# Double early banks, earlier filter split and another store queue in the forward transforms of a two-layer kernel

## The chip, the cores and the metric

The kernel runs on one core of one Trainium2 chip. The metric is the device time of one launch in microseconds. Of several launches the median is given. TensorE (PE) multiplies matrices, VectorE (DVE), ScalarE (ACT) and GpSimd (POOL) work on elements, SyncE (SP) issues most transfers. Each engine runs its own instruction list in order and waits on semaphores for the others.

## The reference

The input is four images of 56 x 56 tokens with 128 channels. Two layers follow. Each adds a mixing step and a token step to a running sum `x`, and each step works on a layer-normalised copy:

```python
x = x + _L0_conv_ref(_ln_c(x), ...)     # 7 x 7 neighbourhood attention, 4 heads
t = t + _L0_ffn_ref(_ln_t(t), ...)      # spectral filters over the 3136 tokens
x = x + _L1_conv_ref(_ln_c(x), ...)     # sums over rows and columns, three linear maps
t = t + _L1_ffn_ref(_ln_t(t), ...)      # batch norm, then a recurrence of 3136 steps
```

The second line is the one that matters here. It convolves every channel over time with 16 filters `phi` (and with their sign-alternated forms), multiplies by matrices `M_plus` and `M_minus`, adds a short autoregressive part with `M_u`, and does so for four experts over the first 1, 1/2, 1/4 and 1/8 of the tokens, of which a gate takes a weighted sum. In the reference the convolution is done with Fourier transforms.

## The kernel before, in words

The spectral step has four stages. A layer norm (`norm(1)`) leaves the tokens in `N`. Then come the **forward transforms**, the stage that the diff touches: 17 transforms `r` = 0 to 16. Transform 0 takes the 16 x 4 filters (`phi_t`), transforms 1 to 16 take one unit each, a phase of time and an image (`n` = `r` - 1; four phases `LPH` by four images `B`). After them a **chunk loop** of 49 chunks of 16 frequencies each multiplies filters, matrices and transformed units (`form`, `apply`), and an inverse stage follows.

One unit goes through the engines in this way. PE turns the unit's tokens (`turn_tokens`, 8 transposes into two PSUM banks), ACT copies them to `xt` (`keep_tokens`). PE multiplies them with `table` (`transform`, L744): first the late half (p = 2, 3, into banks 2 and 3), then the early half (p = 0, 1, into banks 0 and 1), 8 matmuls each. ACT copies the late half to `part1` (`keep_part`), DVE adds and subtracts the two halves (`halve`, L1249 to L1253) into one of two `halves` buffers, POOL unfolds them (`unfold`, L460 to L466) into one of two `u_f` buffers, and POOL stores that to `u_d` in DRAM (L474). PE's early half of transform `r` waits until `halve` of `r` - 1 is done. `part1` is single. `halve` of `r` also waits for POOL's `unfold` of `r` - 2, and `unfold` for the store that last used its `u_f` buffer.

Between the units DVE has other work, written into its loop by hand:

```python
for n in range(LPH * B):
    halve(n + 1, C)
    ...
    if n == 4:
        scales()
        split(m_a[:, :], ...)
    if n == 5:
        split(m_acc[:, 1, :], ...)
        split(mu_sum[:, :, :], ...).then_inc(m_split, 1)
    if n == 6:
        split_filters()
    if n >= 10:
        turn_matrices(n - 10)
```

`sum_experts` and `largest` come ahead of these (n up to 2). `scales` waits for a small table that goes through DRAM (L316, L318). `split` writes a tensor as two half-precision parts. After `m_split` SP stores the split matrices to `m_split_d` in DRAM (12 transfers, L323, L325), waits for them, and loads them back as `m_rows` (7 transfers, L330, L331). Then SP copies the split filters `v16` and `ar_v` into `V_st` (25 transfers, L339, L342, L346). `turn_matrices` (DVE, six times L1316) and two copies on ACT (L1017) wait for all 7 and all 25 and turn `m_rows` into `M_st`.

The chunk loop needs `M_st`, the chunk's filter columns `V_c`, which POOL cuts from `V_st` (`cut_filters`, L481), and the chunk's windows `E`, which POOL makes (`windows`, L489 to L503) from `u_in`, which SP loads from `u_d` (`load_chunk`, L350, L352). SP loads the first chunks after all 16 stores. POOL cuts the first filters after its last unit. PE forms chunk 0 (`form(0, 0, k)`, L766, L771), then goes round the loop: blocks of `form` of the next chunk and of `apply` (L788) of this one. `windows(c)` signals `u_used`, for which the first `apply` of a chunk waits. Banks 6 and 7 take the products in the loop, banks 0 to 5 the formed blocks. Much of the memory is shared: `u_in` and `turned` lie over `u_f`, `G` over `m_rows`, `N`, `table` and `halves`, `V_c` over `mu_sum` and `mu16`.

## Time and profile before

| what | value |
|---|---|
| median of 3 runs | 3732.16 us (3722.77 to 3735.62) |
| profiled execution | 3730.22 us, its span 3728.4 us |
| granted TensorE clock, mean | 0.967 of full speed |
| PE, busy | 3287.7 us (88%) |
| DVE, busy | 1518.4 us (41%) |
| ACT, busy | 1568.7 us (42%) |
| POOL, busy | 623.3 us (17%) |
| forward transforms | from 813.9 us to the first `apply` at 992.1 us |

The span runs from the first to the last instruction of one profiled execution, and all starts are counted from its beginning. Busy times are shares of that span. A wait is the idle time of an engine just before an instruction, put down to what ended last.

### The profile page before, as it was taken

How to read it: one execution, taken by the hardware profiler on the slowest of the kernel's cores; microseconds unless marked ns; L12 is line 12 of the kernel's file. 1: busy time of each engine (PE TensorE's matmuls, PEld its weight loads, DVE VectorE, ACT ScalarE, POOL GpSimd, SP SyncE). 2: the span in 40 equal slices, each digit the busy share in tenths (PEclk: the TensorE clock that was granted, in tenths of full speed). 3: DMA queues.
4: the chain of work that ended last, by engine and by line, in shares of the span. 5: the costliest groups of instructions: out<-in, count | busy, mean ns of one | idle time of the engine just before them, and what ended most of it. 6: DMA issues, size and time to landing. Idle time of an engine off the chain costs nothing.

```text
span 3728.4 us, 165852 instructions
## 1 busy us (share of the span) xinstructions
PE 3287.7 (88%) x68813; PEld 1796.9 (48%) x68813; DVE 1518.4 (41%) x3464; ACT 1568.7 (42%) x5664; POOL 623.3 (17%) x754
## 2 busy tenths in 40 slices
PE   5999999987799999978767888888888888888888
PEld 3455555534588888868323333333333333333333
DVE  5767676686677777759884000000000000000000
ACT  3566575632466666632214333333333333333333
POOL 1011010125644444433020000000000000000000
PEclk8999999998799999988988999999999999999999
DMA  5000000035222222244000000000000000000000
GB/s 98 6 19 2 19 2 19 2 123 157 75 41 42 43 42 42 42 111 133 0 0 1 4 4 4 4 4 4 4 4 4 4 4 4 4 4 4 4 4 5
DMA packets 191635, 101.59 MB, mean 27 GB/s; under 512 B 127793, under 2 KB 179445, under 8 KB 189119
## 3 DMA queue, kind: packets, MB, share of 16 engines
q1 hardware_dynamic: 188584, 85.96, 9.8%
q0 software_dynamic: 2896, 13.64, 1.0%
q8 instruction: 89, 1.46, 0.2%
q14 instruction: 66, 0.53, 0.0%
HBM read 56.67 MB, written 42.14 MB: 27 GB/s over the span
## 4 chain that ended last, share of the span: by engine, by line
PE 29%; ACT 15%; issue 6%; DVE 3%; DVEq 0%; ACTq 0%; POOL 0%; POOLq 0%
PE bank L874 24%; ACT WORK L1080 14%; PE bank L580 1%; PE bank L858 1%; PE bank L866 1%; PE bank L595 1%; DVE N L1147 1%; PE bank L851 0%; DVE sums L1405 0%; PE bank L586 0%; DVE sums L1404 0%; DVE X L1421 0%; ACT A L1069 0%; DVE N L1158 0%; PE bank L840 0%
## 5 line engine op out<-in xcount | busy, mean ns | idle before, releaser
L883 PE MATMUL bank<-spread_w 128*32 128x512 f16 x11656 | 1157.4, 377 | 0.0
L874 PEld LDWEIGHTS bank<-WORK,WT 128*32 128x32 f32 x25088 | 494.7, 108 | 1121.2 <-ACT WORK L1080 1118.2
L1080 ACT ACTIVATE WORK<-bank 128x4 f32<-128x4 f32 x3136 | 542.9, 173 | 1156.8 <-PE bank L874 1156.8
L874 PE MATMUL bank<-WORK,WT 128*32 128x4 f32 x25088 | 769.9, 183 | 185.3 <-ACT WORK L1080 10.6
L1451 DVE COPY WORK<-bank 112x128 f32<-112x128 f32 x112 | 32.6, 291 | 1623.2 <-PE bank L866 1623.2
L1351 DVE COPY G<-bank 128x512 f32<-128x512 f32 x784 | 495.8, 684 | 164.3 <-PE bank L766 99.1
L1028 ACT COPY G<-bank 128x512 f32<-128x512 f32 x784 | 418.8, 594 | 231.2 <-PE bank L766 148.8
L788 PE MATMUL bank<-G,E 128*32 128x128 f32 x12544 | 407.8, 277 | 4.1 <-issue 4.0
L883 PEld LDWEIGHTS bank<-spread_w 128*32 128x32 f16 x11656 | 347.6, 99 | 0.0
L538 POOL TENSOR_TENSOR WORK<-X,WORK 128x112 f32<-128x112 f32 x112 | 53.4, 477 | 1758.9 <-ACT WORK L1080 1758.9
L788 PEld LDWEIGHTS bank<-G,E 128*32 128x32 f32 x12544 | 328.9, 110 | 25.3 <-issue 5.3
L766 PE MATMUL bank<-V_c,M_st 54*128 54x64 f16 x9408 | 183.2, 192 | 15.7 <-POOL V_c L481 14.6
L766 PEld LDWEIGHTS bank<-V_c,M_st 54*128 54x128 f16 x9408 | 159.8, 95 | 56.0 <-issue 55.1
L450 POOL TENSOR_TENSOR WORK<-A,unit 128x280 f32<-128x280 f32 x112 | 73.0, 653 | 603.6 <-PE bank L643 390.9
L636 PE MATMUL bank<-A 32*112 32x280 f32 x896 | 164.6, 445 | 6.8
L1226 DVE COPY WORK<-bank 120x448 f32<-120x448 f32 x224 | 130.3, 619 | 65.5 <-PE bank L658 64.3
L953 ACT ACTIVATE WORK<-WORK 112x280 f32<-112x280 f32 x224 | 116.5, 521 | 39.2 <-DVE WORK L1198 39.2
L953 ACT ACTIVATE A<-A,WORK 112x280 f32<-112x280 f32 x224 | 116.4, 521 | 38.5 <-DVE WORK L1198 38.5
L595 PE MATMUL bank<-SIDE,spread_w 128*128 128x448 f32 x224 | 105.6, 600 | 30.3 <-DVE SIDE L1152 28.5
L821 PE MATMUL bank<-untable,y_w 98*128 98x196 f32 x512 | 101.0, 363 | 35.1 <-DVE y_w L1382 34.7
L744 PE MATMUL bank<-table,xt 98*128 98x392 f32 x256 | 100.3, 546 | 33.3 <-DVE halves L1253 33.3
L922 ACT ACTIVATE SIDE<-N 128x448 f32 (+1 forms) x112 | 61.2, 577 | 146.3 <-DVE N L1147 146.1
(209 smaller groups left out, 3532.9 us busy)
## 6 DMA issues: line engine op xcount, KB each, us to landing
u_freq_d<-u_f POOLq DMA_DIRECT2D x16, 784.0 KB, 4.5
u_in<-u_freq_d SPq DMA_DIRECT2D x49, 256.0 KB, 3.0
y_freq_d<-y_out SPq DMA_DIRECT2D x196, 64.0 KB, 1.6
y_in<-y_freq_d SPq DMA_DIRECT2D x16, 784.0 KB
out_dram<-WORK SPq DMA_DIRECT2D x448, 14.0 KB
A<-in_x_dram SPq DMA_DIRECT2D x4, 1568.0 KB, 19.8
x_parked_d<-X SPq DMA_DIRECT2D x4, 1568.0 KB, 5.9
X<-x_parked_d SPq DMA_DIRECT2D x4, 1568.0 KB, 11.2
```

Of the source, the lines that this page charges most:

```text
L595: pe.matmul(bank[5 + u % 3][:, 0:CH], spread_w[:, u, :], S2[:, 1, :], start=True, stop=True).then_inc(ln_spread, 1)
L636: pe.matmul(bank[i % 3][0:TP, 0:NK], qT[p, t, :], kpad[p, r0:r0 + KR, c0:c0 + KC], start=True, stop=True).then_inc(qk_mm, 1)
L766: mm = pe.matmul(bank[3 * par + LANE[k]][:, 2 * PART * x:2 * PART * (x + 1)], M_st[rows, E_BLOCK * k + x, :], V_c[s][rows, par].rearrange( ...
L788: mm = pe.matmul(bank[6 + s][32 * j:32 * j + 32, g * C:(g + 1) * C], left.rearrange("p m b n -> p (m b n)"), G[s][:, l % 2 * 2 + l // 2, 4 ...
L821: mm = pe.matmul(bank[2 * (n % 2) + h][:, (p % 2) * QUART:(p % 2 + 1) * QUART], y_w[:, n % 2, p, r, c * C:(c + 1) * C], untable[:, c, p, r ...
L874: mm = pe.matmul(bank[s][o:o + C // 4, B * t:B * t + B], WT[:, WV_R, o:o + C // 4], prev, start=False, stop=True, skip_group_check=True)
L883: pe.matmul(bank[6][o:o + C // 4, :], filler[:, o:o + C // 4], filler[:, 0:512], start=True, stop=True, skip_group_check=True)
L953: last = act.activation(logits[s][:, h, :], logits[s][:, h, :], ACT.Exp, bias=aneg[:, 4 * s + h:4 * s + h + 1], accum_out=aden[:, q % 2, t ...
L1028: act.copy(o[:, :, E_BLOCK * k:E_BLOCK * k + n], bank[LANE[k]][:, :].rearrange("p (e n) -> p n e", e=n)).then_inc(g_kept_a, 1)
L1080: act.activation(ys[:, s, B * t:B * t + B], bank[s][:, B * t:B * t + B], ACT.Sigmoid).then_inc(y_ready, 1)
L1226: dve.tensor_copy(probsT[0:120, s, c, :], bank[3 + c][0:120, 0:CH]).then_inc(p_kept_v, 1)
L1351: dve.tensor_copy(o[:, :, E_BLOCK * k + at:E_BLOCK * k + at + n], bank[3 + LANE[k]][:, :].rearrange("p (e n) -> p n e", e=n)).then_inc(g_k ...
```

## The change

It does four things, all between `norm(1)` and the chunk loop.

1. The early half of a transform goes alternately to banks 6, 7 (even `r`) and 0, 1 (odd `r`), so PE waits for `halve` of `r` - 2. The transposes have banks 4 and 5 alone and wait for the unit before to be copied out. PE gets waits on `halved`, `p1_kept` and `xt_kept` ahead of chunk 0, and on `u_made` ahead of the loop.
2. DVE's order: `split_filters` at n = 4, `m_a` at n = 5, `m_acc` and `mu` at n = 6, and the six `turn_matrices` at n = 11, 12, 13, 14 (two) and 15. ACT's two turning copies move from n = 12, 14 to n = 13, 15.
3. The 25 filter transfers into `V_st` leave SP's queue and go to ACT's, behind `keep_part` of n = 6 to 9, in bursts of 4, 8, 4 and 9.
4. POOL cuts the filters of chunks 0 and 1 ahead of the last unit. The last unit's first quarter is stored on its own, right after it is made, and SP's loads of chunks 0 and 1 wait for that and for the other units; the rest of the last unit is stored after it, and `windows` and SP's loop wait for it.

```diff
+EARLY = (6, 0)
...
-            sp.wait_ge(v_split, 1)
-            for par in range(2):
-                for j, h in enumerate((0, 1, 0)):
-                    row = 64 * par + (K + 2) * j
...
-            for s in range(2):
-                sp.wait_ge(u_stored[s], 8 * LPH * B)
+            sp.wait_ge(u_stored[0], 8 * LPH * B)
+            sp.wait_ge(u_stored[1], 8 * LPH * B - 16)
+            sp.wait_ge(u_first, 16)
             load_chunk(0, 0)
             load_chunk(1, 1)
+            sp.wait_ge(u_stored[1], 8 * LPH * B)
...
-                pool.tensor_tensor(quarter[0].rearrange("p j r -> p r j"), a, c, ALU.add)
+                first = pool.tensor_tensor(quarter[0].rearrange("p j r -> p r j"), a, c, ALU.add)
+                if r == LPH * B:
+                    first.then_inc(u_quarter, 1)
+                    pool.wait_ge(u_quarter, 1)
+                    pool.dma_start(u_d.ap()[LPH - 1, B - 1][:, 0:2 * QUART],
+                                   quarter[0].rearrange("p j r -> p (j r)")).then_inc(u_first, 16)
...
+                if n == LPH * B - 1:
+                    pool.wait_ge(v_stacked, 16 * 25)
+                    pool.wait_ge(m_split, 1)
+                    for s in range(2):
+                        cut_filters(s, s)
                 unfold(n + 1, C, u_f[:, n % 2])
+                at = 2 * QUART if n == LPH * B - 1 else 0
...
-            pool.wait_ge(v_stacked, 16 * 25)
+            pool.wait_ge(u_stored[1], 8 * LPH * B)
             for s in range(2):
-                cut_filters(s, s)
                 windows(s, s)
...
-                    if n >= 2:
-                        pe.wait_ge(xt_kept, 2 * n - 3 + h)
-                    o = bank[4 + 2 * (n % 2) + h]
+                    if n >= 1:
+                        pe.wait_ge(xt_kept, 2 * n - 1 + h)
+                    o = bank[4 + h]
...
-                    if r and not h:
-                        pe.wait_ge(halved, r)
+                    if r >= 2 and not h:
+                        pe.wait_ge(halved, r - 1)
                     for p in (2 * h, 2 * h + 1):
+                        o = bank[p if h else EARLY[r % 2] + p]
...
+            pe.wait_ge(halved, LPH * B)
+            pe.wait_ge(p1_kept, LPH * B + 1)
+            pe.wait_ge(xt_kept, 2 * LPH * B)
             for k in range(E_BLOCKS):
                 form(0, 0, k)
+            pe.wait_ge(u_made, LPH * B + 1)
...
+            def stack_filters(part):
+
+                act.wait_ge(v_split, 1)
+                rows = [(par, j, h) for par in range(2) for j, h in enumerate((0, 1, 0))][part * 3 // 2:(part + 1) * 3 // 2]
+                for par, j, h in rows:
+                    row = 64 * par + (K + 2) * j
+                    for l2 in range(2):
+                        l = 2 * l2 + par
+                        act.dma_start(V_st[row:row + K, l2].rearrange("k f r -> k (f r)"),
+                                      v16[K * l:K * l + K, h].rearrange("k f r -> k (f r)")).then_inc(v_stacked, 16)
...
-                if n in (12, 14):
+                if 6 <= n < 10:
+                    stack_filters(n - 6)
+                if n in (13, 15):
...
                 if n == 4:
                     scales()
+                    split_filters()
+                if n == 5:
                     split(m_a[:, :], [m16[:, 0, h, :] for h in range(2)], nrm[:, 11:12])
-                if n == 5:
+                if n == 6:
                     split(m_acc[:, 1, :], [m16[:, 1, h, :] for h in range(2)], nrm[:, 11:12])
                     split(mu_sum[:, :, :], [mu16[:, h] for h in range(2)], nrm[:, 11:12]).then_inc(m_split, 1)
-                if n == 6:
-                    split_filters()
-                if n >= 10:
-                    turn_matrices(n - 10)
+                for m in {11: (0,), 12: (1,), 13: (2,), 14: (3, 4), 15: (5,)}.get(n, ()):
+                    turn_matrices(m)
```

## Rows read from the trace of the kernel before

**Rows 1.** Table by stage: stretch, its length, busy time of each engine, granted clock, DMA:

```profile
813.90:922.20 108.30, 94.52 (x328) 55.50 (x328) 81.23 (x100) 26.35 (x54) 64.43 (x79) 0.91 0.50 158
922.20:941.80 19.60, 0.04 (x2) 0.01 (x1) 4.31 (x7) 0.00 (x0) 9.81 (x16) 0.55 0.52 158
...
976.70:992.10 15.40, 11.97 (x273) 10.15 (x273) 10.77 (x18) 9.88 (x18) 7.75 (x9) 0.50 0.42 100
...
1020.00:1600.00 580.00, 580.00 (x21096) 509.51 (x21097) 444.43 (x704) 390.76 (x748) 270.19 (x306) 1.00 0.23 42
```

**Rows 2.** Waits, 813 to 993 us: total us, times, longest:

```profile
PE bank L744 <- DVE halves L1253: 33.3, 6, 19.6
...
DVE M_st L1316 <- DMA V_st<-ar_v: 22.4, 1, 22.4
```

**Rows 3.** PE in order of time: start, duration, line, count, idle time before:

```profile
941.79 5.60 PE L744 MATMUL bank<-table,xt 98*128 98x392 f32 x8 [19.56 <-DVE halves L1253]
...
954.57 10.94 PE L744 MATMUL bank<-table,xt 98*128 98x392 f32 x32
...
992.10 2.79 PE L788 MATMUL bank<-G,E 128*32 128x128 f32 x48
```

**Rows 4.** DVE in order of time, from `scales` to the first `turn_matrices`:

```profile
864.74 0.41 DVE L1284 TENSOR_REDUCE nrm<-nrm_top 128x2 f32<-128x256 f32 x1
...
869.39 1.29 DVE L1297 TENSOR_SCALAR m<-m_a,nrm 128x2048 f16<-128x2048 f32 x1
870.72 2.35 DVE L1298 SCALAR_TENSOR_TENSOR m<-m_a,nrm,m 128x2048 f16<-128x2048 f32 x1
...
875.35 1.27 DVE L1297 TENSOR_SCALAR m<-m_acc,nrm 128x2048 f16<-128x2048 f32 x1
...
880.36 0.84 DVE L1298 SCALAR_TENSOR_TENSOR mu<-mu_sum,nrm,mu 128x384 f16<-128x384 f32 x1
...
884.54 6.11 DVE L1298 SCALAR_TENSOR_TENSOR v<-v_f,nrm,v 64x1568 f16<-64x1568 f32 x1
...
890.95 1.20 DVE L1308 COPY ar_v<-ar 1x784 f16<-1x784 f16 x2
...
937.49 1.88 DVE L1316 COPY M_st<-m_rows 118x2048 f16<-118x2048 f16 x1 [22.37 <-DMA V_st<-ar_v]
```

**Rows 5.** SP's queue in order of time: start, time to issue, line, transfers:

```profile
894.22 2.22 SPq L330 DMA_DIRECT2D m_rows<-m_split_d  x6
...
896.88 1.24 SPq L339 DMA_DIRECT2D V_st<-v  x2
...
979.37 0.42 SPq L350 DMA_DIRECT2D u_in<-u_freq_d  x1
```

**Rows 6.** DMA, 894 to 928 us: packets, MB, engine share; issues, us to landing:

```profile
q1 hardware_dynamic: 517, 4.18, 52.7%
q0 software_dynamic: 245, 1.39, 12.7%
...
u_freq_d<-u_f POOLq DMA_DIRECT2D x3, 784.0 KB, 23.8
```

**Rows 7.** DMA, 928 to 938 us: packets, MB, share of 16 engines:

```profile
q1 hardware_dynamic: 453, 0.43, 20.3%
```

**Rows 8.** POOL in order of time, from 884 to 991 us:

```profile
884.65 1.03 POOL L460 TENSOR_TENSOR u_f<-halves 128x392 f32<-128x392 f32 x1
...
964.71 1.03 POOL L460 TENSOR_TENSOR u_f<-halves 128x392 f32<-128x392 f32 x1
...
970.94 1.02 POOL L460 TENSOR_TENSOR u_f<-halves 128x392 f32<-128x392 f32 x1
...
975.57 0.57 POOL L474 DMA_DIRECT2D u_freq_d<-u_f  x1 [0.30 <-POOL u_f L466]
...
984.27 1.00 POOL L489 TENSOR_TENSOR turned<-u_in,twist 128x384 f32<-128x384 f32 x1 [7.69 <-DMA twist<-twist_d]
...
990.05 0.40 POOL L481 TENSOR_TENSOR V_c<-V_st,parity 118x128 f16<-118x128 f16 x1
```

More of the change, by code:

```diff
@@ L467, in unfold @@
                 pool.wait_ge(u_made, r + 1)
-            unfold(0, LPH * K, v_f[:, :, :])
-            for n in range(LPH * B):
-                if n >= 2:
-                    pool.wait_ge(u_stored[n % 2], 16 * (n // 2))
-                unfold(n + 1, C, u_f[:, n % 2])
-                pool.dma_start(u_d.ap()[n // B, n % B], u_f[:, n % 2].rearrange("p f r -> p (f r)")).then_inc(u_stored[n % 2], 16)
             def cut_filters(c, s):
@@ L483, in cut_filters @@
                                    ).then_inc(v_cut_out, 1)
+            unfold(0, LPH * K, v_f[:, :, :])
+            for n in range(LPH * B):
+                if n >= 2:
+                    pool.wait_ge(u_stored[n % 2], 16 * (n // 2))
+                if n == LPH * B - 1:
[3 more added lines that the diff above has]
+                        cut_filters(s, s)
+                unfold(n + 1, C, u_f[:, n % 2])
+                at = 2 * QUART if n == LPH * B - 1 else 0
+                pool.dma_start(u_d.ap()[n // B, n % B][:, at:],
+                               u_f[:, n % 2].rearrange("p f r -> p (f r)")[:, at:]).then_inc(u_stored[n % 2], 16)
             def windows(c, s):
@@ L739, in transform @@
                         pe.wait_ge(p1_kept, r)
-                    if r and not h:
-                        pe.wait_ge(halved, r)
+                    if r >= 2 and not h:
+                        pe.wait_ge(halved, r - 1)
                     for p in (2 * h, 2 * h + 1):
+                        o = bank[p if h else EARLY[r % 2] + p]
                         for c in range(FC):
-                            mm = pe.matmul(bank[p][0:rows, 0:2 * QUART], left(p, c), table[:, p, c].rearrange("i r f -> i (r f)"),
+                            mm = pe.matmul(o[0:rows, 0:2 * QUART], left(p, c), table[:, p, c].rearrange("i r f -> i (r f)"),
                                            start=(c == 0), stop=(c == FC - 1))
@@ L995, in keep_tokens @@
                         act.wait_ge(p0_mm, n)
-                    act.copy(xt[:, n % 2, h].rearrange("i c d -> i (c d)"), bank[4 + 2 * (n % 2) + h][0:FR, :]).then_inc(xt_kept, 1)
+                    act.copy(xt[:, n % 2, h].rearrange("i c d -> i (c d)"), bank[4 + h][0:FR, :]).then_inc(xt_kept, 1)
             def keep_part(r, rows):
@@ L1005, in keep_part @@
                 last.then_inc(p1_kept, 1)
+            def stack_filters(part):
[7 more added lines that the diff above has]
+                                      v16[K * l:K * l + K, h].rearrange("k f r -> k (f r)")).then_inc(v_stacked, 16)
+                    for r, first in ((K, 2), (K + 1, 1 - par)):
+                        act.dma_start(V_st[row + r:row + r + 1].rearrange("k l f r -> k (l f r)"),
+                                      ar_v[32 * h:32 * h + 1, first:first + 2].rearrange("k l f r -> k (l f r)")
+                                      ).then_inc(v_stacked, 16)
+                if part == 3:
+                    act.dma_start(V_st[ROWS:64].rearrange("k l f r -> k (l f r)"),
+                                  ar_v[2:2 + 64 - ROWS, 0:2].rearrange("k l f r -> k (l f r)")).then_inc(v_stacked, 16)
             keep_tokens(0)
@@ L1247, in halve @@
                 o = [halves[r % 2][0:rows, i].rearrange("p r f -> p (r f)") for i in range(5)]
-                early, late = ([x[0:rows, 0:2 * QUART] for x in (bank[0], bank[1])], [part1[0:rows, n, :] for n in range(2)])
+                early, late = ([bank[EARLY[r % 2] + p][0:rows, 0:2 * QUART] for p in range(2)], [part1[0:rows, n, :] for n in range(2)])
                 dve.tensor_tensor(o[0], early[0], late[0], ALU.add)
```

15 lines of the change are left out of this document (2 added, 13 removed).

## The prediction, made before the change was run

> **What bounds the kernel now.** I read the table by stage first, then the waits of the changed stage, then each engine in order of time there, then the DMA queues. The stage by stage table [rows 1] says where a gain can be kept: from 1020 to 1600 us TensorE (PE) is busy in 580 of 580 us, so the chunk loop runs at PE's pace, and the stages after it follow one another. The change touches none of that work. What it can do is let the first `apply` (L788) start earlier than 992.10 [rows 3]; from there every microsecond should go through to the end. So the question is what ends last ahead of 992.10.
>
> The waits between 813 and 993 us [rows 2] offer two answers. PE waits 33.3 us for `halve` (L1253). VectorE (DVE) waits 22.4 us in one place, `turn_matrices` L1316, for a transfer into `V_st`. They are one chain. From 922.2 to 941.8 PE does next to nothing [rows 1]: DVE stands at L1316 until 937.49 [rows 4], the `halve` behind it in DVE's order is late, and PE resumes at 941.79 [rows 3]. The part of the 33.3 us before 922 doesn't set the end: units finished sooner there would only reach the same wait sooner. Behind 937.49 come three and a half transforms (941.79 to 954.57 + 10.94 = 965.51) [rows 3], then GpSimd (POOL), which unfolds the last unit from 970.94 and stores it at 975.57, SP's load at 979.37, and `windows(0)` from 984.27 to 990.05 [rows 5, 8]. Call T the end of DVE's wait (937.49). The first `apply` is now at T + 54.6. The sum has two terms: where T goes, and what replaces the 54.6.
>
> **What holds T.** SP issues the `m_rows` transfers at 894.22, the 25 filter transfers from 896.88 on the same queue [rows 5]. From 894 to 928 that hardware queue moves 4.18 MB [rows 6]; `m_rows` is by its shapes six transfers of 18 rows and one of 10, a row being 16384 two-byte numbers: 3.87 MB. From 928 to 938 it moves the last 0.43 MB, in 453 packets [rows 7]: the filters' rest. So `m_rows` took about 33.5 us, and the filters behind it another 9.5. The change takes the filters out of this queue, and also puts `m_rows` later.
>
> **First term, T.** Ahead of it now comes `split_filters`. `scales` starts at 864.74, at the latest, since the load that it waits for doesn't move, and takes 4.65 us, to 869.39 [rows 4]. `split_filters` costs 8.7 us now, 6.11 of them in one instruction (884.54); POOL was unfolding then (884.65) [rows 8]. In its new place POOL has finished its unit, so I take that instruction at 2.35 x 1568/2048 = 1.80, the one before at 1.29 x 1568/2048 = 1.0, and the rest at 1.5 (890.65 to 892.15) [rows 4]: 4.3, at 873.7. Then a `halve` (937.49 + 1.9 to 941.7: 2.35), the split of `m_a` beside an unfold (as `m_acc`'s from 875.35, some 4.25; 3.6 alone), another `halve`, and the split of `m_acc` and `mu` (875.35 to 881.20: 5.85) [rows 4]: `m_split` at 888.5, 7.3 us later than now. SP's twelve stores and their landing take 13.0 us (881.20 to 894.22) [rows 4, 5]: 901.5. `m_rows` without the filters behind it, 33.5: T = 935.0, that is 2.5 us earlier than now. Bounds: `m_rows` by its share of the bytes of that stretch, 3.87 of 4.18 + 1.39 MB [rows 6], is 23.3 us, T = 925; as long as everything took together, 43.3 us, T = 945.
>
> The row at 884.54 is where a rule is to be weighed. DVE's instruction began 0.1 us ahead of POOL's L460, POOL's ran at its usual 1.0 us, and DVE's took 6.11 where 1.8 was due [rows 4, 8]. The Trainium skill, SBUF — State Buffer, section Who interferes with whom, says that the instruction which issues second blocks fully until the first is finished. By that rule a split that starts beside an unfold loses at most one POOL instruction, and T would stay near 935; by this row a split can lose 4.3 us, and the two splits that now stand right behind a `halve` are exposed. The trace disagrees with the rule in this instance. I keep 4.3 us as an upper bound, once: T = 939.
>
> **ScalarE's queue.** The 25 filter transfers go to ACT in bursts of 4, 8, 4 and 9. The trace has no ACT issue; the nearest rows are SP's, two in 1.24 us [rows 5], and POOL's, 0.57 (975.57) [rows 8]. At 0.62 it is 15.5 us, in bursts of up to 5.6. ACT is busy 26.35 of 108.3 us here [rows 1], and a unit lasts 6.0 us ((965.51 - 941.79 - 2.8) / 3.5). `keep_tokens` and `keep_part` of the next unit stand behind each burst, PE behind them; a burst spills a microsecond or so into the next unit. I cost it at nothing, and the cover is DVE's wait: `halve(8)` ends near 891, PE then does units 10 to 14 in five times 6.0 and is through at 922, 13 us before T. The filters are issued by about 900, ahead of `m_rows`, so their landing no longer ends the wait.
>
> **Second term, behind T.** DVE's wait moves from behind the twelfth `halve` to behind the thirteenth (n = 11), and with two bank pairs PE needs the `halve` of two units back, not of the last. So at T two transforms are left instead of three and a half. With T as zero: `turn_matrices`, `halve(13)` and PE's resumption at +4.3 as now (937.49 to 941.79) [rows 3, 4], +5.2 with `keep_part` between. Two units are 10.94; PE comes out of 13 us of standing still. In rows 1 the granted clock of the empty stretch is 0.55, its lower level of 1.2 GHz, and the first 8 matmuls afterwards took 5.60 us where 10.94/4 is the full-clock time [rows 3], so add 2.8: +18.9. `halve(16)` behind two turns at n = 14: +22.3; the last turn: +24.3. PE's filter blocks may start then, with 11.97 us of work [rows 1], to +36.3.
>
> POOL unfolds unit 13 from +4.4, at the pace of its last units (964.71 to 970.94, 6.23): three units to +23.1, then both `cut_filters` (0.40 each, 990.05) moved ahead of the last unit: +23.9 [rows 8]. Their added waits (`v_stacked`, `m_split`) are long met; the last unfold stands behind them. The first quarter is 1.0 us and 0.3 of wait, its store lands in at most the 3.8 of a whole one (975.57 to 979.37): SP loads at +29.0 and `windows(0)` starts 4.9 later (979.37 to 984.27) [rows 5, 8]: +33.9. The full store, which `windows` now waits for, is there at 23.9 + 4.6 + 3.8 = +32.3. `windows(0)` takes 5.8: `apply` at +39.7 instead of +54.6. That is 14.9 us. PE's new waits (`halved`, `p1_kept`, `xt_kept`, `u_made`) are all met before +36.3, and SP's wait for the last store stands behind both loads.
>
> Sum: 2.5 + 14.9 = 17.4 us. The profiled execution, 3730.2 us with a span of 3728.4, becomes 3712.8; it lies 1.9 below the median of the runs, so 3715.
>
> **Rivals.** (a) Late landing: `m_rows` still needs 43 us beside the stores of `u_f`, which meanwhile come faster. For it: three such stores took 23.8 us each beside `m_rows` [rows 6]. Against: two in flight are all that `u_f` allows, now as then. T = 945, gain 7.4: 3725.
> (b) Early landing, T = 925: gain 27: 3705. Against: those stores go on.
> (c) The first quarter's own store buys nothing, because it lands no sooner than the full one: SP loads at +32.3 instead of +29.0, gain 14: 3718.
> (d) Slower: the filters' transfers on their own queue meet the `m_split_d` writes, whose landing T waits for. If that last landing (4.2 of the 13.0) becomes the 23.8 us that stores needed beside `m_rows` [rows 6], T = 954.6 and the kernel is 2.2 us slower, 3734; it decides at T = 952.4, and a loss over 0.3% needs T beyond 964. Against: the filters are 0.74 MB (118 rows of 6272 bytes). The Trainium skill, DMA: Bandwidth & Descriptors, section Issuing engines are not separate DMA queues, says that transfers started by several engines run on the same DMA engines and interleave, and that only issue time is saved; by it (d) and (a) gain weight. The slow stores beside `m_rows` [rows 6] agree with it.
> (e) ACT's issues cost 2.0 us each instead of 0.6: 35 us more, 13 of it covered and some in ACT's free time; gain near 5: 3727.
>
> **How the numbers follow.** About 0.3% (11.2 us) is what a measurement of this kernel can tell from no change. The forecast (T from 931 to 939, gain 13 to 21, 3711 to 3719) gets 0.50, (c) 0.06, (b) 0.12, (a) 0.17, (e) 0.08, (d) and its like 0.07. Faster: 0.68, the first three; within 0.3%: 0.25, which is (a) and (e); slower 0.07. The range leaves out about 2 in 10, the ends of (b) and of (d): 3704 to 3728.
>
> **What would show it.** Right: `m_split` at 886 to 892; the first `m_rows` issue near 901, PE idle from about 922 to 940 with units 15 and 16 behind it; L1316 waiting for `m_rows` and not for `V_st`; first `apply` near 975; the loop's length unchanged. Wrong: T beyond 945; ACT issues over 1 us; PE short of unit 14 when DVE's wait begins; POOL far behind DVE at the last unit; or `windows(0)` waiting for the last store.

## The result, and the profile of the changed kernel

| | before | after |
|---|---|---|
| median of 12 runs | 3730.40 us (3722.77 to 3736.26) | 3724.07 us (3719.76 to 3729.78) |
| profiled execution, its span | 3730.22 us, 3728.4 us | 3721.62 us, 3719.7 us |
| first `apply` | 992.10 | 985.02 |

The ratio of after to before is 0.998, 95% interval 0.9972 to 0.9988: the kernel is faster by 4.5 to 10.4 us, 6.3 by the medians. That is a gain, but one within 0.3%. The forecast was 3715 and a gain of 17.4 us; the time lies inside the stated range, and less than half of the gain came. The likeliest case, with its own 3711 to 3719, is refuted. 3724 is next to rival (a)'s 3725, but not by (a)'s way, as the rows show; that nearness is chance.

The stage by stage table of after, against [rows 1] (stretch, its length, busy time of PE, PE's weight loads, DVE, ACT and POOL, granted clock, DMA share, GB/s):

```profile
813.80:924.00 110.20, 99.29 (x362) 60.53 (x363) 80.12 (x105) 27.86 (x58) 76.07 (x95) 0.95 0.52 167
924.00:942.00 18.00, 0.83 (x8) 0.62 (x6) 3.49 (x5) 0.00 (x0) 4.92 (x8) 0.60 0.49 146
...
1020.00:1600.00 580.00, 580.00 (x21064) 509.54 (x21055) 444.31 (x703) 390.09 (x747) 271.19 (x307) 1.00 0.22 42
```

The loop is as full of PE as it was. From its first `apply` to the start of the inverse stage it took 670.7 us before and 669.9 after, and the rest 2065.6 and 2064.8. So the question is the same as ahead of the run: what happens up to the first `apply`. PE still stands still, now from 924 to 943.9, where [rows 1] had 922 to 942.

DVE of after in order of time (start, duration, line, operation, count, idle time before), against [rows 4]:

```profile
867.67 1.84 DVE L1321 SCALAR_TENSOR_TENSOR v<-v_f,nrm,v 64x1568 f16<-64x1568 f32 x1
...
874.76 2.99 DVE L1321 SCALAR_TENSOR_TENSOR m<-m_a,nrm,m 128x2048 f16<-128x2048 f32 x1
...
938.51 1.88 DVE L1339 COPY M_st<-m_rows 118x2048 f16<-118x2048 f16 x1 [24.29 <-DMA m_rows<-m_split_d]
...
946.85 2.08 DVE L1339 COPY M_st<-m_rows 118x2048 f16<-118x2048 f16 x1
...
953.89 3.89 DVE L1339 COPY M_st<-m_rows 118x2048 f16<-118x2048 f16 x2
...
959.49 0.57 DVE L1272 TENSOR_TENSOR halves<-bank,part 128x392 f32<-128x392 f32 x1 [1.71 <-POOL u_f L458]
```

The instruction that took 6.11 us at 884.54 takes 1.84 in its new place. `turn_matrices` (now L1339) waits for `m_rows` and no longer for `V_st`, but T, the end of that wait, is 938.51: 1.0 us later than before. SP's queue says why (start, time to issue, line, transfers), against [rows 5]:

```profile
886.12 0.32 SPq L324 DMA_DIRECT2D m_split_d<-m  x1
...
901.77 3.37 SPq L331 DMA_DIRECT2D m_rows<-m_split_d  x6
...
971.55 0.41 SPq L335 DMA_DIRECT2D u_in<-u_freq_d  x1
```

`m_split` comes at 886.1, but the stores behind it land only 15.6 us later, and `m_rows` takes 36.7 us from 901.77. The DMA queues of after in the first of these stretches, 886 to 902 us (packets, MB, share of 16 engines; q1 is SP's queue, q10 ACT's, q0 POOL's), against [rows 6, 7]:

```profile
q1 hardware_dynamic: 1728, 2.36, 41.3%
q0 software_dynamic: 334, 1.89, 29.9%
q10 hardware_dynamic: 464, 0.41, 16.6%
```

The filters now move beside the stores that T waits for. The same queues in the second stretch, 902 to 938 us:

```profile
q1 hardware_dynamic: 182, 3.87, 43.5%
q0 software_dynamic: 495, 2.75, 21.4%
```

Twice the bytes of `u_f` stores of [rows 6] now move beside `m_rows`. Behind T the place to read is POOL, against [rows 8]. POOL of after in order of time:

```profile
942.91 2.54 POOL L447 TENSOR_TENSOR u_f<-halves 128x392 f32<-128x392 f32 x1 [9.52 <-DVE halves L1276]
...
947.11 2.29 POOL L456 TENSOR_TENSOR u_f<-halves 128x196 f32<-128x196 f32 x1
...
951.40 1.03 POOL L447 TENSOR_TENSOR u_f<-halves 128x392 f32<-128x392 f32 x1
...
953.51 0.60 POOL L455 TENSOR_TENSOR u_f<-halves 128x196 f32<-128x196 f32 x1
954.07 4.17 POOL L456 TENSOR_TENSOR u_f<-halves 128x196 f32<-128x196 f32 x1
...
960.25 1.03 POOL L447 TENSOR_TENSOR u_f<-halves 128x392 f32<-128x392 f32 x1
...
962.34 2.30 POOL L455 TENSOR_TENSOR u_f<-halves 128x196 f32<-128x196 f32 x1
...
967.20 0.76 POOL L466 TENSOR_TENSOR V_c<-V_st,parity 118x128 f16<-118x128 f16 x2
...
973.53 0.56 POOL L481 DMA_DIRECT2D u_freq_d<-u_f  x1 [0.30 <-POOL u_f L458]
...
978.93 0.99 POOL L488 TENSOR_TENSOR turned<-u_in,twist 128x384 f32<-128x384 f32 x1 [4.85 <-DMA u_freq_d<-u_f]
```

Four instructions stand out: 2.54, 2.29, 4.17 and 2.30 us where 1.03, 0.60, 0.60 and 0.60 are usual. Each began within 0.5 us behind the start of a turn copy on DVE, and ended 0.5 to 0.9 us, its own usual length, behind the copy's end; the one at 954.07 stood through two copies (953.89 + 3.89 = 957.78). Together they cost 8.5 us. The rows show two of the signs of failure that had been named. POOL is far behind DVE at the last unit, which DVE has halved by 961.95 and POOL takes up at 967.92. And `windows(0)` waits for the last store (the last row). PE in order of time, against [rows 3]:

```profile
943.86 12.82 PE L743 MATMUL bank<-table,xt 98*128 98x392 f32 x32 [19.03 <-ACT part L1007]
...
985.02 2.79 PE L787 MATMUL bank<-G,E 128*32 128x128 f32 x48 [2.43 <-POOL E L502]
```

The 32 matmuls of the last two units are done by 956.7, 18.2 us behind T (18.9 forecast). From there on PE isn't what the first `apply` waits for; POOL is.

### The profile page after: what moved, and what is told of

It is laid out like the page before. It is cut to its first block, busy times and chain, and to the rows that moved or that the text cites. A ratio compares the mean times of both kernels' runs of the same rounds, so it can differ in the third digit from the quotient of the medians.

```text
span 3719.7 us, 165856 instructions
## 1 busy us (share of the span) xinstructions
PE 3281.1 (88%) x68813; PEld 1795.7 (48%) x68813; DVE 1515.0 (41%) x3464; ACT 1570.5 (42%) x5664; POOL 627.9 (17%) x755
## 4 chain that ended last, share of the span: by engine, by line
PE 29%; ACT 15%; issue 6%; DVE 3%; DVEq 0%; ACTq 0%; POOL 0%; POOLq 0%
PE bank L877 24%; ACT WORK L1103 14%; PE bank L578 1%; PE bank L869 1%; PE bank L861 1%; PE bank L593 1%; DVE N L1170 1%; PE bank L854 0%; DVE sums L1428 0%; PE bank L584 0%; DVE sums L1427 0%; DVE X L1444 0%; PE bank L824 0%; ACT A L1092 0%; DVE N L1181 0%
## 5 line engine op out<-in xcount | busy, mean ns | idle before, releaser
L765 PEld LDWEIGHTS bank<-V_c,M_st 54*128 54x128 f16 x9408 | 159.8, 95 | 55.6 <-issue 54.6
L956 ACT ACTIVATE WORK<-WORK 112x280 f32<-112x280 f32 x224 | 116.5, 521 | 38.4 <-DVE WORK L1221 38.4
L578 PE MATMUL bank<-X,mean_w 128*128 (+1 forms) x224 | 98.0, 583 | 26.9 <-issue 12.2
```

Of the source, the lines that this page charges most:

```text
L578: pe.matmul(bank[u][:, 0:CH], mean_w[:, :], X[:, ds((4 * i + u) * CH, CH)], start=True, stop=True).then_inc(ln_mean, 1)
L765: mm = pe.matmul(bank[3 * par + LANE[k]][:, 2 * PART * x:2 * PART * (x + 1)], M_st[rows, E_BLOCK * k + x, :], V_c[s][rows, par].rearrange( ...
L956: last = act.activation(logits[s][:, h, :], logits[s][:, h, :], ACT.Exp, bias=aneg[:, 4 * s + h:4 * s + h + 1], accum_out=aden[:, q % 2, t ...
```

## The experiments

All kernels start from the changed one unless said otherwise. The stage's first transpose lay anywhere from 810 to 826 us in the profiled executions, ahead of all that was edited; so places are counted from it. "T" is the first turn copy on DVE, "behind T" the way from there to the first `apply`, ratios are to the kernel before, run on the same chip. Single executions of a kernel scatter by 7 to 16 us, which is why the places in the profile carry most of the verdicts: besides the start of the stage, the way from the first `apply` to the end varies, from 2729.3 to 2737.0 us. The places scatter too. e1, e3, e10 and e13 change nothing ahead of T, and with after they have T at 123.7 to 126.8, the stores at 14.6 to 15.6 and `m_rows` at 36.6 to 39.4; e2, e6 and e9 change nothing behind T and take 46.3 to 47.2 there. What differs by less than that can't be told apart here.

| kernel | `m_split` | stores | `m_rows` | T | behind T | first `apply` | median us | ratio (95%) |
|---|---|---|---|---|---|---|---|---|
| before | 67.3 | 13.0 | 43.3 | 123.6 | 54.6 | 178.2 | 3730.40 | 1 |
| after | 72.3 | 15.6 | 36.7 | 124.7 | 46.5 | 171.2 | 3724.07 | 0.998 (0.9972 to 0.9988) |
| e1 turns by a reduction | 72.3 | 15.0 | 36.8 | 124.1 | 48.8 | 172.9 | 3728.65 | 0.999 (0.9979 to 1.0001) |
| e2 filters back on SP | 72.4 | 10.6 | 43.9 | 127.0 | 47.0 | 173.9 | 3727.73 | 0.9987 (0.9976 to 0.9999) |
| e3 no first quarter | 72.5 | 14.9 | 39.4 | 126.8 | 48.7 | 175.5 | 3727.59 | 0.9992 (0.9980 to 1.0005) |
| e4 banks alone, on before | 64.6 | 13.1 | 44.4 | 122.0 | 55.0 | 177.0 | 3732.92 | 1.0000 (0.9987 to 1.0012) |
| e5 DVE's order back | 65.7 | 13.1 | 41.6 | 120.4 | 52.6 | 173.0 | 3722.94 | 0.997 (0.9959 to 0.9982) |
| e6 rows spread | 72.4 | 14.6 | 55.7 | 142.7 | 47.2 | 190.0 | 3743.63 | 1.0032 (1.0022 to 1.0042) |
| e7 order back, rows spread | 65.6 | 13.6 | 56.5 | 135.8 | 46.3 | 182.1 | 3735.12 | 1.0011 (1.0002 to 1.0020) |
| e8 banks undone | 76.4 | 14.5 | 37.4 | 128.3 | 45.9 | 174.2 | 3730.10 | 0.9989 (0.9980 to 0.9998) |
| e9 rows of 36 | 72.5 | 14.4 | 34.9 | 121.7 | 46.3 | 168.0 | 3720.75 | 0.9961 (0.9947 to 0.9974) |
| e10 turns shared | 72.3 | 15.2 | 38.4 | 125.9 | 43.6 | 169.6 | 3721.09 | 0.996 (0.9946 to 0.9973) |
| e11 e9 and e10 | 72.3 | 15.0 | 32.2 | 119.5 | 44.1 | 163.7 | 3715.35 | 0.9947 (0.9934 to 0.9961) |
| e12 e11, order back | 64.8 | 13.9 | 39.4 | 118.2 | 49.6 | 167.8 | 3720.09 | 0.9961 (0.9948 to 0.9975) |
| e13 straight copies | 72.5 | 14.6 | 36.6 | 123.7 | 38.2 | 161.9 | 3722.92 | 0.9984 (0.9972 to 0.9995) |
| e14 few stores | 72.5 | 12.6 | 36.5 | 121.6 | 47.2 | 168.8 | 3718.59 | 0.9969 (0.9958 to 0.9979) |

("Stores" is from `m_split` to the first `m_rows` issue, "`m_rows`" from there to T. In before, e2, e4, e5 and e7 it is a filter transfer that ends the wait at T, and in e12 no transfer ends it: DVE comes late by itself.)

### What holds POOL behind T: e1, e13 and e10

**e1, turns by a reduction.** DVE turns the blocks with a reduction over an axis of length one instead of a copy.

```
-dve.tensor_copy(M_st[..., lo:lo + 16, :], m_rows[..., lo:lo + 16].rearrange("p d e -> p e d"))
+dve.tensor_reduce(M_st[..., lo:lo + 16, :], m_rows[..., lo:lo + 16].rearrange("p d e -> p e d").unsqueeze(3), AX.X, ALU.max)
```

> The changed kernel with DVE's six turns of m_rows written as a reduction over an axis of one element instead of a copy; the same elements are moved and the result is the same. Lock theory (a copy on DVE stops POOL's unfold until it ends, which made POOL's last three units 8.7 us apart instead of 6.2): POOL's instructions behind T all take 0.6 or 1.0 us, the last unfold starts some 6 us earlier, right behind the last halve, the first apply is near 979 instead of 985.0, and the time is about 6 us less, near 3718. Rival (POOL is slow there for its own reasons, its stores or their issue): POOL's long instructions stay, the first apply stays at 985 and the time at 3724. A reduction may be slower than the copy's 1.9 us; up to 2.3 us it costs nothing, since POOL and not DVE is behind.

DVE of e1 in order of time:

```profile
953.85 3.71 DVE L1339 TENSOR_REDUCE M_st<-m_rows 118x2048 f16<-118x2048 f16 x1
...
960.26 7.24 DVE L1339 TENSOR_REDUCE M_st<-m_rows 118x2048 f16<-118x2048 f16 x2
```

POOL of e1 in the same stretch:

```profile
960.50 1.02 POOL L447 TENSOR_TENSOR u_f<-halves 128x392 f32<-128x392 f32 x1 [1.16 <-DVE halves L1276]
961.48 0.60 POOL L453 TENSOR_TENSOR u_f<-halves 128x196 f32<-128x196 f32 x1
...
964.28 0.61 POOL L458 TENSOR_TENSOR u_f<-halves 128x196 f32<-128x196 f32 x1
...
969.95 1.02 POOL L447 TENSOR_TENSOR u_f<-halves 128x392 f32<-128x392 f32 x1 [3.41 <-DVE halves L1276]
```

Beside 7.24 us of DVE's turning POOL runs at its usual pace: no instruction is held. But the reduction takes 3.6 us where the copy takes 1.88, so now POOL waits 3.41 us for DVE's `halve`, and behind T it is 2.3 us longer than after. The holding is confirmed; its worth isn't, and the forecast of 3718 is missed.

**e13, straight copies.** DVE copies the same blocks without turning them, so `M_st` holds untransposed matrices there.

```
-m_rows[0:64 + ROWS, :, lo:lo + 16].rearrange("p d e -> p e d")
+m_rows[0:64 + ROWS, lo:lo + 16, :]
```

> VectorE copies its six blocks of m_rows without turning them, so that M_st holds untransposed matrices there and the result isn't the reference's; the number of copies, their waits and their places stay. Theory (the failed term is POOL held by the turn copies: 2.54, 2.29, 4.17 and 2.30 us where 1.03, 0.60, 0.60 and 0.60 are usual, 6.8 us of it before the unfold of unit 15 ends): a straight copy, at 0.6 to 1.3 us instead of 1.88, holds POOL for less or not at all, units 13 to 15 take 5.3 to 6.0 us each behind T instead of 8.5, 8.9 and 7.0, cut_filters comes at T + 22 to T + 24 instead of T + 28.7, and the first apply at T + 40 to T + 43 instead of T + 46.5. Rival (PE, back from 20 us of standing still, and the halve behind it set the pace of the units, whatever POOL does): POOL waits for halves instead, cut_filters stays at T + 27 to T + 29 and the first apply at T + 45 to T + 47.

DVE of e13 in order of time, its pair of copies:

```profile
957.05 2.11 DVE L1339 COPY M_st<-m_rows 118x2048 f16<-118x2048 f16 x2
```

POOL of e13:

```profile
945.96 1.32 POOL L447 TENSOR_TENSOR u_f<-halves 128x392 f32<-128x392 f32 x1 [7.43 <-DVE halves L1276]
...
957.29 1.32 POOL L447 TENSOR_TENSOR u_f<-halves 128x392 f32<-128x392 f32 x1
958.58 1.04 POOL L453 TENSOR_TENSOR u_f<-halves 128x196 f32<-128x196 f32 x1
...
963.32 0.76 POOL L466 TENSOR_TENSOR V_c<-V_st,parity 118x128 f16<-118x128 f16 x2
```

The straight copies take 0.69 us and still hold POOL, but never for more than 0.5 us at a time. Units 13 to 15 take 6.0, 5.3 and 6.0 us, `cut_filters` comes at T + 20.6 and the first `apply` at T + 38.2, 8.3 us nearer to T than after and 1.5 nearer than the prediction's T + 39.7. Of the 8.3 us 1.2 come from DVE's shorter copy alone: POOL begins at T + 3.2 instead of T + 4.4. The three units bring the rest, 17.4 us instead of 24.3. The rival, that PE coming out of its stand sets the pace, is refuted. The timed runs don't show it: their median is only 5.5 us below before's, with an interval of 1.9 to 10.4, no better than after's, while the profiled execution took 3719.17. The nine runs lie in two groups, 3715 to 3719 and 3723 to 3729; what parts them no trace here shows.

**e10, turns shared.** ACT makes four of the eight turns instead of two, DVE four instead of six.

```
-if n in (13, 15):                                              # ACT
+for m in {13: (0,), 14: (1,), 15: (2, 3)}.get(n, ()):
-for m in {11: (0,), 12: (1,), 13: (2,), 14: (3, 4), 15: (5,)}  # DVE
+for m in {11: (0,), 12: (1,), 13: (2,), 15: (3,)}
```

> The changed kernel with two of DVE's six turns given to ACT (DVE at n = 11, 12, 13, 15; ACT one at 13, one at 14, two at 15). Lock theory, as the reduction showed it (all of POOL's instructions short, but DVE late at 3.6 us a turn): without the two turns at n = 14 POOL loses 3.6 us less, the last halve comes 4 us earlier, the last unfold starts 4 to 6 us earlier behind T, and the first apply is at T + 41 to 43 instead of T + 46.5: 3 to 5 us less time. Rival (ACT's copies of 3.7 us block POOL in the same way, or come too late for PE's filter blocks): T + 46 or more, no gain.

ACT of e10 in order of time, its last two copies:

```profile
966.55 7.36 ACT L1040 COPY M_st<-m_rows 118x2048 f16<-118x2048 f16 x2
```

POOL of e10 beside them:

```profile
967.37 1.04 POOL L447 TENSOR_TENSOR u_f<-halves 128x392 f32<-128x392 f32 x1
...
971.15 2.32 POOL L458 TENSOR_TENSOR u_f<-halves 128x196 f32<-128x196 f32 x1
```

ACT's copies are twice as long (3.7 us) and hold nobody; the one long POOL row goes with DVE's last copy (970.86, 2.15 us). Behind T: 43.6 instead of 46.5, just short of the forecast 41 to 43.

### The parts one by one: e2, e3, e4, e8, e5

**e2, filters back on SP.** The 25 filter transfers go behind `m_rows` on SP's queue again; `split_filters` stays early.

```
-                if 6 <= n < 10:
-                    stack_filters(n - 6)
...
+            sp.wait_ge(v_split, 1)
+            for par in range(2):
```

> The changed kernel with the 25 filter transfers back on SP's queue, behind m_rows, as before the change; all else as changed. Theory that the filters on ACT's queue meet the stores to m_split_d (which took 15.6 us from m_split to the first m_rows issue, 13.0 before): the stores fall back to 13.0 us and m_rows to 33.5, m_rows is through near 932.5, but the filters land 9.5 us behind it, so DVE's wait ends near 942 instead of 938.5 and the time is about 3.5 us more than the changed kernel, 3727 to 3728. Rival (the ACT queue has no part in it): stores still 15.6 us, m_rows through at 938.5, filters at 948, and the whole gain is gone: 3733.

The stores land in 10.6 us instead of 15.6, and the wait for everything then ends 43.9 us behind instead of 36.7. Moving the filters to ACT's queue cost 5.0 us at one place and brought 7.2 at the next; the first `apply` says 2.7 us for it, which is no more than T scatters by.

**e3, no first quarter.** The last unit is stored whole, and SP waits for that.

```
-if r == LPH * B: ... pool.dma_start(u_d.ap()[LPH - 1, B - 1][:, 0:2 * QUART], ...)
-sp.wait_ge(u_stored[1], 8 * LPH * B - 16); sp.wait_ge(u_first, 16)
+sp.wait_ge(u_stored[1], 8 * LPH * B)
```

> The changed kernel without the separate store of the last unit's first quarter: one whole store, and SP's first loads wait for it. If the quarter's store hides the loads behind the rest of the unfold: SP's first load moves from 971.6 to about 976.5 and windows(0) from 978.9 to about 981.3, a loss of 2 to 3 us, 3726 to 3727. If the last store's landing, for which windows waits anyway, is what holds windows, and the extra store only makes it land later: no loss, 3724 or a little less.

Behind T it is 48.7 instead of 46.5: the quarter's own store is worth some 2 us. The first `apply` is 4.3 us later, but 2.1 of it arise ahead of T, where nothing was changed, and give the scatter of one profile.

**e4, banks alone**, on the kernel before: `EARLY`, the two bank pairs that PE writes and ACT and DVE read, and PE's waits that go with them, nothing else. **e8, banks undone**, the other way round on the changed kernel; the core of e8:

```
-o = bank[p if h else EARLY[r % 2] + p]
+o = bank[p]
-if r >= 2 and not h: pe.wait_ge(halved, r - 1)
+if r and not h: pe.wait_ge(halved, r)
```

> The kernel before with the double early banks alone. The prediction's claim is that what PE gains ahead of DVE's wait only reaches that wait sooner, except for the half unit by which PE may now run ahead of DVE: T stays at 937.5, PE stands with one transform more done, and since POOL's queue of units follows DVE the first apply gains 0 to 3 us: 3727 to 3730. Rival (PE's waits of 33 us for halve are a cost of their own): over 10 us less, below 3720.

> The changed kernel without the second pair of early banks: PE's early half waits for the halve of the unit before again. Theory (T is set by DVE, SP and the transfers): up to T little changes, since DVE hardly waits for PE there; m_split is up to 4 us later, because DVE loses the time that PE's wait costs around n = 4. Behind T PE has half a transform more to do, but POOL and not PE is last: first apply 2 to 5 us later, 3726 to 3729. Rival (the second pair carries the gain): back to 3730 or more.

Both agree on where the banks act: `m_split` comes 2.7 us earlier with them alone (67.3 to 64.6) and 4.1 us later without them (72.3 to 76.4). Behind T neither differs from its parent by over 0.6. Alone they bring no time that can be measured; in the changed kernel the first `apply` is 3.0 us later without them, about the scatter of T. e8's median, 3730.10, is the one that its rival named, but before took 3732.20 on that chip; the intervals of its ratio and of after's overlap, so what the banks are worth in the changed kernel stays open.

**e5, DVE's order back.** `split_filters` stands behind the other splits again (n = 6), and the filters' transfers one unit later.

```
 if n == 4:
     scales()
-    split_filters()
+    split(m_a[:, :], ...)
 ...
+if n == 6: split_filters()
```

> The changed kernel with the matrices split first again (m_a at n = 4, m_acc and mu at n = 5, the filters at n = 6) and ACT's bursts one unit later (n = 7 to 10). Theory: T is set by m_split, SP's stores and m_rows alone, so the earlier m_split (65 to 67 us behind the stage's first transpose instead of 72.3), and stores that no longer meet the filters (13 us instead of 15.6), move T from 124.7 to about 65 + 13 + 38 = 116 us behind the first transpose; what follows T stays 46.5, the first apply comes at 163 instead of 171.2, and the time is 7 to 8 us less than the changed kernel, near 3716. Rival: the filters, issued some 16 us later and now beside m_rows, land after it and end the wait themselves: T stays near 122 to 125 and the time at 3722 to 3724.

T comes 4.3 us earlier, not 8.7, and then behind T 6.1 us are lost. The rival named the reason for the first: the filters, issued later, end the wait ([4.08 <-DMA V_st<-ar_v] at 937.03), while SP's queue moved its last packet of `m_rows` before 934. The waits of e5 from 813 to 1000 us (in total, times, longest):

```profile
DVE halves L1272 <- POOL u_f L458: 23.7, 5, 15.1
POOL u_f L447 <- DMA u_freq_d<-u_f: 23.5, 2, 19.7
```

With both chains closer together DVE stands 23.7 us behind POOL, POOL 23.5 us behind its stores, and fewer units are done when T comes: POOL is inside one and has five more to unfold, where after had four. Its median, 3722.94, can't be told from after's. So the order of the splits, which pushes `m_split` by 6.7 us, costs nothing that can be measured.

### The size of the m_rows term: e6, e7, e14, e9

**e6, rows spread.** The six transfers of 18 rows become 16 rows each plus 12 single rows cut in 16 pieces. **e7** is e6 with e5's order.

```
-sp.dma_start(m_rows[row:row + K + 2]..., m_d.ap()[par, h])
+sp.dma_start(m_rows[row:row + K]..., m_d.ap()[par, h, 0:K])
+sp.dma_start(m_rows[r:r + 1].rearrange("k (a d) e -> k a (d e)", a=16), ...)   # 12 times
```

> The changed kernel with m_rows loaded in another form: six transfers of 16 rows, twelve of one row cut into 16 pieces, and the one of 10 rows, instead of six of 18 rows and one of 10; the same bytes to the same places. In the first 4 us of m_rows before the change, with nothing beside it, it moved 147 GB/s, while a store of u_f, 128 rows, moved 373 GB/s by itself. Theory (the 18-row form keeps only a part of the DMA engines busy): m_rows takes 20 to 25 us instead of 36.7, T comes 12 to 15 us earlier, PE reaches its wait without standing much, and the time is 8 to 14 us less than the changed kernel, 3710 to 3716. Rival (the rate is set by the few partitions written, whatever the form): m_rows stays near 36 us and the time at 3724; twelve issues more would cost up to 7 us.

> The last two together: matrices split first, filters one unit later, and m_rows in the other form. If both theories hold, m_rows is through about 100 us behind the first transpose, before DVE comes to the first turn (n = 11, near 100 to 103), the wait is gone, PE runs its units without standing, the first apply comes near 150 and the time is 17 to 22 us less than the changed kernel, 3702 to 3707. If only the order works: 3716; if only the form: 3710 to 3716; if what follows T grows instead (POOL held up by the turns and by units that come faster), the gain stops at 10 us or so.

`m_rows` takes 55.7 us, and in e7 the wait ends after 56.5. The DMA queue of SP in e6, 902 to 925 us, and then 940 to 959 us:

```profile
q1 hardware_dynamic: 152, 2.23, 77.5%
...
q1 hardware_dynamic: 24, 0.39, 4.8%
```

Up to 925 the engines are busier (77.5% instead of after's 43.5%) and yet move no more, 97 GB/s where after moved 107 from 902 to 938. By 932, though, 3.15 of the 3.87 MB are through; what makes the load long is its end, where the last 0.39 MB take 19 us with less than one of the 16 engines at work for it. Whether the groups of 16 rows or the cut single rows leave this end e6 can't tell, as it changed both. Both kernels are slower, e6 by 0.3% (0.2 to 0.4%).

**e14, few stores.** The `u_f` stores of units 7 to 13 write 16 of 128 rows; the other rows are filled with numbers of the input long before the stage.

```
+rows = 16 if 6 <= n < 13 else C
-pool.dma_start(u_d.ap()[n // B, n % B][:, at:], u_f[:, n % 2]...)
+pool.dma_start(u_d.ap()[n // B, n % B][0:rows, at:], u_f[0:rows, n % 2]...)
```

> The stores of u_f for units 7 to 13 (the ones issued from 882 to 944 us) write 16 of 128 rows; the other rows of u_freq_d get numbers of the input at the kernel's start, so the result isn't the reference's. Theory (the landing of the m_split_d stores and m_rows share the DMA engines with the u_f stores, 1.89 MB in the first and 2.75 MB in the second): the stores land in 10 to 13 us instead of 15.6, m_rows in 28 to 33 instead of 36.7, T comes 6 to 12 us earlier from the stage's start, and POOL no longer waits 15.4 us for a store. Rival (m_rows is limited by itself, seven transfers that each reach 10 or 18 partitions): m_rows stays at 35 to 38 us, the landing of the stores at 14 to 16, T at 124 to 126 us from the stage's start. Behind T both expect the time of the changed kernel, T + 45 to T + 48.

The queues of e14 from 903.5 to 940 us:

```profile
q1 hardware_dynamic: 182, 3.87, 48.4%
q0 software_dynamic: 128, 0.40, 6.0%
```

With 0.40 MB of stores beside it instead of 2.75, `m_rows` still takes 36.5 us. The theory is refuted there and the rival holds: the stores beside it are not what limits `m_rows`. The stores behind `m_split` do land sooner, in 12.6 us instead of 15.6, as the theory and not the rival has it. Behind T the same kernel shows the holding turned round. DVE of e14:

```profile
955.32 10.07 DVE L1343 COPY M_st<-m_rows 118x2048 f16<-118x2048 f16 x2
```

POOL of e14 beside it:

```profile
955.14 0.59 POOL L458 TENSOR_TENSOR u_f<-halves 128x196 f32<-128x196 f32 x1
...
957.70 1.58 POOL L485 DMA_DIRECT2D u_freq_d<-u_f  x1 [0.30 <-POOL u_f L461]
959.31 1.02 POOL L450 TENSOR_TENSOR u_f<-halves 128x392 f32<-128x392 f32 x1
```

Here it is DVE that needs 10.07 us for 3.8 us of work, while every POOL instruction on elements takes its usual time; only the issue of the store takes 1.58 us instead of 0.57. POOL was inside an instruction when the pair came up at 955.32 (955.14 to 955.73). But so it was in after at 953.89 (953.51 to 954.11), and there POOL's next instruction stood. Which of the two engines stands is thus not settled by which was running. Behind T it costs as much either way: 47.2.

**e9, rows of 36.** Two groups of rows go in one transfer: two transfers of 36 rows, two of 18 and one of 10. The order of the filters on ACT's queue changes with it, so that the products stay the same.

```
-for j, h in enumerate((0, 0, 1)): sp.dma_start(m_rows[row:row + K + 2]..., m_d.ap()[par, h])
+sp.dma_start(m_rows[row:row + 2 * (K + 2)]..., m_d.ap()[par].rearrange("h k n -> (h k) n"))
+sp.dma_start(m_rows[row + 2 * (K + 2):row + ROWS]..., m_d.ap()[par, 0])
```

> The changed kernel with the stack's order changed (matrices 0, 1, 0 and filters 0, 0, 1 instead of 0, 0, 1 and 0, 1, 0: the same three products), so that m_rows is loaded in two transfers of 36 rows, two of 18 and one of 10 instead of six of 18 and one of 10. The last series showed that 16-row transfers, which keep the engines busier, are slower. Theory (the rate grows with the number of partitions that one transfer reaches): two thirds of the bytes go at up to twice the rate, m_rows takes 25 to 30 us instead of 36.7, T comes 7 to 12 us earlier, and the time is 5 to 12 us less than the changed kernel. Rival (the stores of u_f beside it set the pace of that stretch, or the rows are too few in either form): m_rows within 3 us of 36.7, the time within 3 us of the changed kernel.

`m_rows` takes 34.9 us instead of 36.7, and 32.2 in e11, where the rest of the code ahead of T is the same. Both lie below the 36.6 to 39.4 of the kernels with groups of 18, so larger groups seem to help, by 2 to 4 us; how much of that is the scatter of single profiles isn't settled. The theory's 25 to 30 us are refuted.

### Together: e11 and e12

**e11** is e9 and e10 together, **e12** is e11 with e5's order.

> The last two together. If both theories hold the gains add, since one lies ahead of T and the other behind: first apply 10 to 16 us earlier than in the changed kernel, 3708 to 3714. If a T that comes earlier only uncovers POOL's queue of units (its stores beside m_rows were slow), less than the sum: 3 to 8 us.

> All of it with the matrices split first and the filters one unit later. The order alone moved T by 4 us and lost it again behind T, because POOL's stores beside m_rows held DVE (23.7 us of waiting for POOL). If m_rows in rows of 36 frees those stores, the earlier T is kept: another 3 to 5 us, 3704 to 3710. If not: no less than the run before.

e11 has its first `apply` 7.6 us earlier than after and a median of 3715.35, a ratio of 0.9947 (0.9934 to 0.9961), which doesn't overlap with after's: it beats both kernels. That is just outside its forecast of 3708 to 3714. e12 brings T 1.4 us earlier still and loses 5.5 us behind it, as e5 did: there T waits for no transfer any more, DVE comes to it from a `halve` that stood 19.0 us behind POOL, and POOL 22.4 us behind a store. Its 3720.09 is above e11's 3715.35, though the intervals of the ratios still overlap.

## Why the prediction was wrong

**The step that failed** is in the second term: "POOL unfolds unit 13 from +4.4, at the pace of its last units (964.71 to 970.94, 6.23): three units to +23.1". The start was right to the tenth (942.91 is T + 4.4), the pace was not: 8.5, 8.9 and 7.0 us, and `cut_filters` at T + 28.7. The step took the pace of one unit, in which a copy happened to cost little. POOL of the kernel before shows the other kind too:

```profile
941.89 2.57 POOL L460 TENSOR_TENSOR u_f<-halves 128x392 f32<-128x392 f32 x1 [4.18 <-DVE halves L1253]
...
950.09 2.57 POOL L460 TENSOR_TENSOR u_f<-halves 128x392 f32<-128x392 f32 x1 [1.41 <-DVE halves L1253]
...
969.36 1.56 POOL L474 DMA_DIRECT2D u_freq_d<-u_f  x1 [0.30 <-POOL u_f L466]
```

DVE's turn copies of that kernel behind the first stand at 941.65, 949.85, 956.32, 962.47 and 967.97. The first two of these held an unfold instruction for 1.5 us each, where [rows 8] had 1.03 as its length. The other three fell on the issue of a store, which took 2.04, 1.62 and 1.56 us where 0.57 is usual (975.57 in [rows 8]); the 1.0 us of the last was hidden inside the 6.23, and that copy itself took 2.83 us instead of 1.88. After's copies come at other places of the unit, one of them twice as long, since two turns stand together at n = 14. The working goes out even: unheld units with a 0.57 us store issue take 5.3 us, three of them 15.8; 8.5 us of holding makes it 24.3, which is 942.91 to 967.20. e13 takes most of the holding away and comes out at T + 38.2, 1.5 us nearer than the forecast.

The Trainium skill, SBUF — State Buffer, section Who interferes with whom, says that DVE's copies can take the path to memory that it shares with GpSimd, that the later of the two stands still until the first is through, and that a reduction on trn2 never does that. The prediction weighed this rule at the splits, for DVE's loss alone, and not at the turns, where POOL is the one to lose. e1's rows (0.60 us beside 7.24) agree with it. After's 4.17 and e14's 10.07 say more, and here the measurement decides: an engine stood not for one instruction but through several of the other's, until there was a gap between them. Nor do the starts tell which engine stands: at 884.54 [rows 4, 8] DVE's instruction began first and stood, and at 953.89 and 955.32 a copy began in the midst of one of POOL's instructions, with POOL standing once and DVE once.

**The rest of the second term.** Of the 6.8 us that are missing (8.1 instead of 14.9), 5.6 is POOL up to `cut_filters`. The last unit then took 5.6 us to its store instead of 4.6, with the quarter's own wait and issue in it, and that store landed 5.4 us later instead of 3.8, beside the loads of `u_in` and `twist`. So `windows(0)` waited for the store at T + 40.4, and not for SP's load. This was to have been a spare 1.6 us; it became the last wait. The quarter's own store landed in 2.3 us (969.22 to 971.55) and brought 2.2 (e3): rival (c) is refuted, by little.

**The first term** was forecast at 2.5 us and came out at -1.0. From the 935.0: 2.4 less, 2.6 and 3.2 more make 938.4, where the trace has 938.51. `m_split` was the 2.4 earlier (886.1) because `scales` began at 862.07, 2.7 us ahead of the 864.74 that the prediction had called the latest. The second bank pair does that: from the first transpose `scales` begins at 48.3 in after and 48.4 in e4, the kernels that have it, and at 50.8 in before and e8. The rest came as said: 1.84 us in the long instruction of the early `split_filters`, and the splits behind a `halve` lost only 0.6 and 0.2 us in their long instructions, not 4.3. Two terms were too small. The stores' landing was taken over as 13.0 and measured 15.6; it is 10.6 with the filters on SP (e2) and 12.6 with few `u_f` stores (e14), so it depends on both, and rival (d) was right in its mechanism at 2.6 to 5.0 us of the 19.6 that it supposed. `m_rows` was read as 33.5, by taking the filters' last 10 us off; it is 36.5 to 36.7, the filters on the same queue added only 7, and the `u_f` stores nothing that e14 shows: rival (a)'s reason, contention, is refuted. The Trainium skill, DMA: Bandwidth & Descriptors, section Issuing engines are not separate DMA queues, says that transfers of several queues interleave on the same engines; the landing of the stores agrees with it (10.6 us in e2, 15.6 in after).

**What held**: the order of the waits up to T, PE idle from 924 to 943.9 with two units left, PE's 18.2 us for them, the loop's unchanged length, and that ACT's issues stay covered. They were dearer than costed: the 21 from 880 us on took 20.5 us, 1.0 each instead of 0.62, two of them 3.13 at 896.69, at the edge of the "over 1 us" that it had named as a sign of failure; the three queues together took 87.8% of the DMA engines' time then (886 to 902). PE was through at 924 all the same, 14.5 us before T, so rival (e) came about in small and cost nothing.

## What to carry to other kernels

When work is moved, its price and that of its new neighbours have to be read from rows in which the same two engines were busy side by side; a pace taken from one stretch in which they happened not to meet is too good. In a stage that waits on two chains, an order that brings both closer together can cost behind the wait what it gains ahead of it (e5, e12): price an edit at the last common point, here the first `apply`. A larger busy share of the DMA engines doesn't make a load land sooner: look at its last packets, and try its groups both ways (e6 and e9).

## What the runs showed of the hardware

- A turn copy on DVE (f16, 118 x 2048, 1.88 us) and POOL's elementwise instructions exclude one another, and the one that stands can do so through several of the other's instructions, until a gap: POOL's instruction needed 4.17 us instead of 0.60 beside two copies (after), DVE's two copies 10.07 instead of 3.8 beside POOL (e14). Which of them stands these runs don't settle. ACT's copies (3.7 us) and DVE's reductions (3.6 us) held nothing (e10, e1).
- A load of 3.87 MB from DRAM into 118 partitions took 36.5 us in groups of 18 rows with 0.40 MB of stores beside it and 36.7 with 2.75 (36.6 to 39.4 in four more kernels), 32 to 35 in groups of 36, and 55.7 in groups of 16 with the odd rows cut in 16 pieces, of which the last 0.39 MB took 19 us. Why the group matters no run here settles.
